# A selective-scan mixer: one scan input made by GpSimd in SBUF, another moved to TensorE's diagonal blocks

### What is the reference?

```python
dBC = xc @ W_x.T                                    # xc: after conv and silu
delta = softplus(dBC[..., :64] @ W_dt.T + b_dt)
Bm, Cm = dBC[..., 64:80], dBC[..., 80:96]
deltaA = jnp.exp(delta[..., None] * A)              # (b, l, d, n)
BX = delta[..., None] * Bm[:, :, None, :] * xc[..., None]
_, hs = jax.lax.associative_scan(combine, (deltaA, BX), axis=1)   # h = deltaA * h + BX
y = jnp.einsum('bldn,bln->bld', hs, Cm) + Dp * xc
out = y * jax.nn.silu(z) @ W_out.T
```

### What was edited?

State 10's scan input is made by GpSimd: a row of B is stored in DRAM beside the rows of C, loaded back spread over all 128 partitions (`brow`), and multiplied by u into a buffer in SBUF (`ubrow`), at state 1 of the same step. The two scans of state 10 read `ubrow` in SBUF, not PSUM. State 14 leaves the group that VectorE multiplies and takes state 10's place among the diagonal blocks of TensorE. Some semaphores are joined.

```diff
+        brow = sb("brow", [P, HALF])
+        ubrow = sb("ubrow", [P, CH, HALF])
...
-        PRODUCT = (0, 4, 8, 12, 14)
-        DIAGONAL = tuple(n for n in range(0, NST, 2) if n not in PRODUCT)
-        PE_MADE = CH * (NST - len(PRODUCT))
+        PRODUCT = (0, 4, 8, 12)
+        POOLED = 10
+        DIAGONAL = tuple(n for n in range(0, NST, 2) if n not in PRODUCT and n != POOLED)
+        PE_MADE = CH * (NST - len(PRODUCT) - 1)
...
-                sp_.dma_start(c_rows[parity(f)], dbc[BROW + NST:P, :]).then_inc(s_crows, 16)
+                sp_.dma_start(c_rows[parity(f), 0:NST], dbc[BROW + NST:P, :]).then_inc(s_crows, 16)
+                sp_.dma_start(c_rows[parity(f), NST:], dbc[BROW + POOLED:BROW + POOLED + 1, :]).then_inc(s_crows, 16)
+
+            def load_b(g):
+                sp_.wait_ge(s_crows, 32 * (g + 1))
+                sp_.sem_inc(carrier, 1)
+                if past(g, 1):
+                    sp_.wait_ge(s_pooled, g)
+                    sp_.sem_inc(carrier, 1)
+                sp_.dma_start(brow[:, :], c_rows[parity(g), NST, :].partition_broadcast(P)).then_inc(s_brow, 16)
...
+                    if n == 13 and has(g + 1):
+                        load_b(g + 1)
+                    if n == 1 and not past(g, 1):
+                        load_b(g)
...
+                if n == POOLED:
+                    return
...
+                    source = ps_bx[n % 2 * CH + c][:, :]
                     if n in PRODUCT:
                         dve.wait_ge(s_bu, g * len(PRODUCT) + PRODUCT.index(n) + 1)
+                    elif n == POOLED:
+                        dve.wait_ge(s_pooled, g + 1)
+                        source = ubrow[:, c, :]
                     else:
                         dve.wait_ge(s_bx, made(g, n) + c + 1)
-                    dve.tensor_tensor_scan(hbuf[:, n % RING, c, :], abuf[:, n % RING, c, :], ps_bx[n % 2 * CH + c][:, :],
+                    dve.tensor_tensor_scan(hbuf[:, n % RING, c, :], abuf[:, n % RING, c, :], source,
                                            hstate[:, bass.ds(g * (NST * CH) + n * CH + c, 1)],
                                            ALU.mult, ALU.add).then_inc(s_scan, 1)
...
+            def pooled_product(g):
+                if past(g, 1):
+                    pool.wait_ge(s_scan, 2 * ((g - 1) * NST + POOLED) + 2)
+                else:
+                    pool.wait_ge(s_u, 1)
+                pool.wait_ge(s_brow, 16 * (g + 1))
+                b = brow[:, :].unsqueeze(1).broadcast_to([P, CH, HALF])
+                pool.tensor_tensor(ubrow[:, :, :], u[parity(g)][:, :, :], b, ALU.mult).then_inc(s_pooled, 1)
...
+                    if n == 1:
+                        pooled_product(g)
```

More of the change, by code:

```diff
@@ L137, in mamba @@
         s_consts = sem("constants_set")
-        s_aexp = sem("a_exponentiated")
-        s_aneg = sem("a_negated")
+        s_aneg = sem("a_exponentiated_then_negated")
         s_wmean = sem("w_in_averaged")
         s_wout = sem("w_out_centred")
-        s_wc = sem("w_in_centred")
-        s_taps = sem("taps_made")
+        s_wc = sem("w_in_centred_then_taps_made")
         s_xin = sem("xin_loaded")
@@ L173, in mamba @@
         s_bu = sem("u_times_b")
+        s_brow = sem("b_row_loaded")
+        s_pooled = sem("u_times_b_by_pool")
         s_a = sem("decay_ready")
@@ L207, in has @@
             return not isinstance(g, int) or 0 <= g < STEPS
-        PRODUCT = (0, 4, 8, 12, 14)
-        DIAGONAL = tuple(n for n in range(0, NST, 2) if n not in PRODUCT)
-        PE_MADE = CH * (NST - len(PRODUCT))
+        PRODUCT = (0, 4, 8, 12)
+        POOLED = 10
+        DIAGONAL = tuple(n for n in range(0, NST, 2) if n not in PRODUCT and n != POOLED)
+        PE_MADE = CH * (NST - len(PRODUCT) - 1)
         def made(g, n):
             g, n = (g - 1, n + NST) if n < 0 else (g, n)
-            return PE_MADE * g + CH * (n - sum(p < n for p in PRODUCT))
+            return PE_MADE * g + CH * (n - sum(p < n for p in PRODUCT) - (POOLED < n))
         def ring_of(g, n):
@@ L283, in load_c @@
                 if n == 0:
-                    sp_.wait_ge(s_crows, 16 * (g + 1))
+                    sp_.wait_ge(s_crows, 32 * (g + 1))
                     sp_.sem_inc(carrier, 1)
@@ L568, in _ @@
             turn_x(0)
-            pe.wait_ge(s_taps, 1)
+            pe.wait_ge(s_wc, 2)
             f_xc(0, 0, range(TAPS))
@@ L659, in f_split @@
                 if past(f, 1):
-                    act.wait_ge(s_crows, 16 * f)
+                    act.wait_ge(s_crows, 32 * f)
                     act.wait_ge(s_dt, 2 * f)
@@ L803, in _ @@
             act.wait_ge(s_wchan, 16)
-            act.activation(aneg[:, :, :], alog, ACT.Exp).then_inc(s_aexp, 1)
+            act.activation(aneg[:, :, :], alog, ACT.Exp).then_inc(s_aneg, 1)
             f_root(1)
@@ L811, in _ @@
             f_bT(0)
-            act.wait_ge(s_aexp, 1)
+            act.wait_ge(s_aneg, 1)
             act.activation(aneg[:, :, :], aneg[:, :, :], ACT.Copy, scale=-1.0).then_inc(s_aneg, 1)
             f_softplus(0)
-            act.wait_ge(s_aneg, 1)
+            act.wait_ge(s_aneg, 2)
             decay(0, 0)
@@ L977, in _ @@
             dve.tensor_tensor(w_tap[:, :, :], cw_rows[:, :, :],
-                              w_in[:, 0:DI].unsqueeze(1).broadcast_to([P, TAPS, DI]), ALU.mult).then_inc(s_taps, 1)
+                              w_in[:, 0:DI].unsqueeze(1).broadcast_to([P, TAPS, DI]), ALU.mult).then_inc(s_wc, 1)
             f_stats(1)
@@ L2244, in build @@
     x1 = nc.dram_tensor("x1_rows", [SEQS * LENGTH, D], F32, kind="Internal").ap()
-    c_rows = nc.dram_tensor("c_rows", [2, NST, HALF], F32, kind="Internal").ap()
+    c_rows = nc.dram_tensor("c_rows", [2, NST + 1, HALF], F32, kind="Internal").ap()
     v_rows = nc.dram_tensor("v_rows", [2, GT * P, D], F32, kind="Internal").ap()
```

### What did one profiled run look like?

One profiled execution on the slowest core, in us unless ns is written; L12 is line 12 of the kernel. 1 busy time (PEld: TensorE's weight loads), 2 busy tenths in 40 slices (PEclk: granted clock), 3 DMA queues, 4 the chain that ended last, 5 costly groups with the idle time before them and its releaser, 6 DMA issues. The chain is left out here.

```text
span 1210.6 us, 28499 instructions
## 1 busy us (share of the span) xinstructions
PE 1094.2 (90%) x8578; PEld 907.1 (75%) x8578; DVE 1055.1 (87%) x1975; ACT 1031.6 (85%) x2201; POOL 903.0 (75%) x683
## 2 busy tenths in 40 slices
PE   7799999999999999999999999986889997989990
PEld 3588787887877878788688787875467776989990
DVE  6799999999999999999999999995688887667773
ACT  4999999999999999999999999893488895668883
POOL 6589888897887978888788898884436776554555
PEclk9899999999999999999999999997899999989995
DMA  3233334333232333423333333441565556776650
GB/s 113 67 100 99 103 92 118 87 107 105 92 117 82 109 100 101 109 95 98 97 104 105 92 102 92 119 137 48 150 166 139 154 145 184 254 232 228 225 175 25
DMA packets 149316, 147.24 MB, mean 122 GB/s; under 512 B 46704, under 2 KB 99506, under 8 KB 149198
## 3 DMA queue, kind: packets, MB, share of 16 engines
q1 hardware_dynamic: 143854, 133.24, 38.6%
q0 software_dynamic: 5344, 12.63, 3.0%
HBM read 103.44 MB, written 23.17 MB: 105 GB/s over the span
## 5 line engine op out<-in xcount | busy, mean ns | idle before, releaser
L1026 POOL TENSOR_TENSOR cm<-rows_or_blocks 128x1024 f32<-128x1024 f32 x256 | 605.4, 2374 | 124.6 <-DVE rows_or_blocks L870 124.3
L870 DVE TENSOR_TENSOR_SCAN rows_or_blocks<-abuf,hstate,bank_pair 128x512 f32<-128x512 f32 x512 | 614.1, 1260 | 25.2 <-ACT abuf L696 9.4
L477 PE MATMUL bank_pair<-ident,cm 128*128 128x128 f32 x2048 | 257.9, 274 | 3.0 <-POOL cm L1026 3.0
L477 PEld LDWEIGHTS bank_pair<-ident,cm 128*128 128x128 f32 x2048 | 232.0, 141 | 3.9 <-POOL cm L1026 3.9
L457 PE MATMUL bank_pair<-ident,ub 128*128 128x128 f32 x1024 | 145.1, 279 | 31.8 <-ACT ub L707 17.9
L696 ACT ACTIVATE abuf<-delta,aneg 128x512 f32<-128x512 f32 x256 | 166.2, 709 | 1.9 <-DVE rows_or_blocks L870 1.8
L696 ACT ACTIVATE abuf<-xg_or_delta,aneg 128x512 f32<-128x512 f32 x256 | 166.2, 708 | 1.3 <-DVE xg_or_delta L850 1.3
L457 PEld LDWEIGHTS bank_pair<-ident,ub 128*128 128x128 f32 x1024 | 114.0, 141 | 67.1 <-DVE rows_or_blocks L870 30.4
L372 PE MATMUL bank_pair<-xnT,rows_or_blocks 128*128 128x512 f32 x256 | 125.0, 605 | 1.0 <-DVE rows_or_blocks L977 1.0
L2228 POOL DMA_INDIRECT out<-res,tokens x71 | 73.7, 1038 | 66.8 <-DVE res L2199 49.2
L707 ACT ACTIVATE ub<-vs_or_uT,bT 128x256 f32<-128x256 f32 x256 | 108.4, 495 | 0.2
(11 more groups left out here) (284 smaller groups left out, 2055.2 us busy)
## 6 DMA issues: line engine op xcount, KB each, us to landing
rows_or_blocks<-c_rows SPq DMA_DIRECT2D x256, 256.0 KB, 3.3
w_of_tile<-w SPq DMA_DIRECT2D x71, 256.0 KB
rows_or_blocks<-routed SPq DMA_DIRECT2D x71, 128.5 KB, 2.5
xin<-in_x SPq DMA_DIRECT2D x16, 256.0 KB, 3.7
xres<-in_x SPq DMA_DIRECT2D x16, 256.0 KB, 3.8
x_rows<-x1t SPq DMA_DIRECT2D x16, 256.0 KB, 3.6
xg_or_delta<-x_rows SPq DMA_DIRECT2D x16, 256.0 KB, 3.8
v_rows<-vs_or_uT SPq DMA_DIRECT2D x16, 256.0 KB
```

The costliest lines, as they stand in the source:

```text
L477: mm = pe.matmul(ps_y[j // 2][:, (j % 2 * CH + c) * P:(j % 2 * CH + c + 1) * P], cm[:, n % CM_RING, c, j * P:(j + 1) * P], ident[:, :], is ...
L870: dve.tensor_tensor_scan(hbuf[:, n % RING, c, :], abuf[:, n % RING, c, :], ps_bx[n % 2 * CH + c][:, :], hstate[:, bass.ds(g * (NST * CH) + ...
L1026: pool.tensor_tensor(cm[:, n % CM_RING, :, :], hbuf[:, n % RING, :, :], c, ALU.mult).then_inc(s_cm, 1)
```

### How long did it take before?

| | |
|---|---|
| time, median of 3 | 1210.82 us |
| the profiled execution: its time, its span | 1212.31 us, 1210.6 us |
| busy: TensorE matmul, VectorE, ScalarE, GpSimd | 1094.2, 1055.1, 1031.6, 903.0 us |
| of the stretch 500 to 700 us: TensorE, VectorE, ScalarE, GpSimd | 192.71, 193.83, 188.88, 171.36 us |
| granted TensorE clock, share of full speed | 0.973 |

### Faster or slower?

Change in run time: +1.1%.

| | before | after |
|---|---|---|
| median of the runs beside each other | 1209.88 us (6 runs) | 1223.01 us (6 runs) |
| ratio | | 1.0112, 95% interval 1.0098 to 1.0126 |
| span of the profiled execution | 1210.6 us | 1223.5 us |
| granted TensorE clock | 0.973 | 0.975 |

The change made the kernel 13.1 us slower; the forecast was 1219 us, in a range of 1196 to 1235.

A forecast was written before the change was run, and what follows sets the result against it. The prediction took VectorE to set the pace in the mixer: 1.9 us a step lost at state 10's read less 1.4 us saved is 0.5 us, times 16, 8 us slower; 1219 us, range 1196 to 1235.

The forecast's parts named there:

- VectorE sets the pace: In the mixer: VectorE bounds the time, its scans waiting only 13.3 of 450 us, TensorE and ScalarE close behind.
- The read from SBUF excludes GpSimd: At state 10's scans: two SBUF inputs and GpSimd's products shut each other out, costing 1.9 us a step.
- a whole further product of 2.37 us: At state 10's second scan: it might wait for a whole GpSimd product, 2.37 us.
- State 14's product taken off VectorE: In each of 16 steps: saves 1.21 us and about 0.2 us of waiting, 1.4 us, 22.7 us in all.
- TensorE is no worse: At the diagonal blocks: TensorE swaps one state's blocks for another's and loses four transposes, so stays no worse.
- the 1195 us: State 10's scans slip between GpSimd's instructions, at most 0.4 us lost, 1.0 us a step gained; faster had 0.30.
- GpSimd has room for the product: In each step: GpSimd's added product costs 2.37 us, against 6.9 us a step that it idled.

### Why the forecast of a slower kernel held, and which step of it missed

The main cause of the 13.1 us is that the two scans of state 10 take both inputs from SBUF while GpSimd is multiplying. With that read alone put into the kernel before, and nothing else moved, it took 1234.69 us against 1208.12 us, 26.6 us more. With that read alone taken back out of the changed kernel, it took 1213.16 us, so about two thirds of its loss went with the read. In what is left VectorE waits mostly for TensorE, at the blocks of state 2 that come behind state 14's: 10.8 us in nine steps.

*VectorE sets the pace, so what it loses or gains counts.* Right for the loss: a scan kept waiting on VectorE went straight into the time. Two steps took 101.90 us after and 100.25 us before, and 16 steps of that difference are 13.2 us.

*The read from SBUF excludes GpSimd, 1.9 us a step.* Right in kind, a little too large. The first scan of the pair was recorded for 2.81 us, the first 1.7 us of it beside a product of GpSimd, where the second took 1.25 us. From the end of the statistics to the end of the pair it was 4.14 us against 2.62 us before, 1.52 us a step. The second scan did not wait, though the forecast feared a whole further product of 2.37 us there: GpSimd's next product needs both scans of state 10, and it had only a small copy to do in between.
The Trainium skill, SBUF — State Buffer, section Who interferes with whom, says that a VectorE instruction with two SBUF inputs contends with a GpSimd instruction that reads SBUF, and that the one that comes second is blocked for the whole of the other. The trace agrees on both engines: the scan at 2.81 against 1.25 us, and GpSimd's copy at 1.12 against 0.19 us.

*State 14's product taken off VectorE saves 1.4 us a step, 22.7 us in all, and TensorE is no worse.* This step missed. TensorE has no more matmuls than before, but not at the same places. Where state 10's blocks are gone it now idled, 0.86 us for GpSimd's u and 0.74 us for ScalarE's u transposed. State 14's blocks, 1.95 us, fall at the end of a step, in a stretch of 23.35 us up to the end of state 2's blocks in the next step, of which TensorE was busy for 23.32 us. VectorE then waited for TensorE's blocks at state 2, 0.92 us in a step; before, it did not wait for these blocks from 250 to 700 us. With state 14 moved alone, and every scan's second input in PSUM, the kernel took 1216.47 us, 8.4 us more than before: VectorE's busy time fell by 13.1 us in 450 us, and nothing was gained. With state 10 already read from SBUF, the same move brought the kernel from 1233.39 to 1223.01 us, 10.4 us. So the gain of 22.7 us that the sum set against the read was not there to be had, and the 1195 us that the forecast gave for a read that costs next to nothing was out of reach: even with the read in PSUM the changed kernel took 1213.16 us. The two misses are of opposite sign: a cost of 1.9 us a step that was 1.52, and a gain of 1.4 us a step that was 0.7 (the 1.52 less the 0.82 us that a step became longer). That they left 1223.01 us so near the 1219 us forecast is in part luck.

The four combinations of the two moves show that they are not a sum (ratios to the kernel before):

| | state 14 on VectorE | state 14 on TensorE's blocks |
|---|---|---|
| state 10 on TensorE's blocks | 1 | 1.0060 |
| state 10 by GpSimd, read in SBUF | 1.0217 | 1.0112 |

State 14's move costs 0.6% where state 10's blocks are still on TensorE, and gives about 1.0% back where they are gone and VectorE has been slowed by the reads: then TensorE has the time. State 10's move costs in either case.

*GpSimd has room for the product.* Right: in the kernel with the read put back in PSUM, where GpSimd still made it, VectorE waited for GpSimd's products only 3.8 us in nine steps. The forecast's room of 6.9 us a step was divided by 9.5 steps; the 289 scans in the same 450 us make 9 steps of 32, so it was 7.3 us.

What stays open: how much of the wait at state 2 could be had back by another place for state 14's blocks in TensorE's order. That was not tried.

### What carries over to other kernels?

Where VectorE sets the pace and its scan reads one input in PSUM and one in SBUF, moving the first to SBUF was not free here: it cost the rest of the GpSimd instruction that was running then, 1.52 us a step, and 1.7 to 1.9 us with the read alone. The product that GpSimd made lay in SBUF, so it brought that cost along.
Work taken off the busiest engine is worth what the next engine leaves of it, and for that the place in the order counts as much as the total: here TensorE's total fell and it was late all the same.

### What was not expected of the hardware?

The exclusion went both ways and also caught a tiny instruction: GpSimd's copy of 128x4 numbers was recorded as 1.12 us, and 0.19 us elsewhere in the same step. And the wait is inside the scan's recorded length (2.81 us) and partly in idle time with no releaser, so the view of waits does not name it; the mean of the group (1942 against 1259 ns) shows it.
